# Patch-embedding weight centred as it arrives, variance taken straight from the accumulator, token means added back at the end

## The edit

The embedding weight is centred over its 256 outputs piece by piece on VectorE as it lands (times 256 minus its sum), and the bias is centred too, its mean by a small product inside the first embedding. The squares of the first half are then taken by ScalarE straight from the accumulator; the two copies into `h` go to VectorE, behind the squares and ahead of the decay preparation. `mean1` and `deviation(0, c)` are gone. Weights land by SyncE's queue and patches by ScalarE's, the other way round from before. The token means of the embedding are computed by two groups of six products in banks of their own, where `warm_wkv` stood, stored in the memory of `x_lo`, and added to the output means by one more product with `ident` each. `WARM` goes from 9 to 7 products, `WARM_WKV` from 28 in three groups to 9.

```diff
-WARM = 9
-WARM_WKV = (12, 8, 8)
+WARM = 7
+WARM_WKV = 9
...
+        wtok_mean = ffn_lo[:, 0, :].bitcast(fp32).rearrange("p (k n) -> p k n", k=PK)
+        hmean = x_lo[:, :, :, :].rearrange("p c b t -> p (c b t)").bitcast(fp32).rearrange("p (c t) -> p c t", c=CH)
...
@@ scalar
+            for k in range(PK):
+                act.wait_ge(wtok_sum_ready, k + 1)
+                act.activation(wtok_mean[:, k, :], mean_w[:, :], ACT.Copy, scale=wtok_sum[:, k:k + 1])\
+                    .then_inc(wtok_mean_ready, 1)
...
             def square(n, c):
-                if (n, c) in HALVED:
+                if (n, c) == (0, 0):
+                    for b in range(FB):
+                        act.wait_ge(tok_done, b + 1)
+                        act.activation(sq[:, 0, b, :], bank(TOKB[0] + b), ACT.Square, bias=tok_c[:, b:b + 1],
+                                       scale=1.0 / D).then_inc((sq_half_ready, sq_ready)[b], 1)
...
+            def hmean_out(c):
+                act.wait_ge(hmean_done, c + 1)
+                act.activation(hmean[:, c, :], bank(HMEANB[c]), ACT.Identity, bias=tok_mean[:, 0:1])\
+                    .then_inc(hmean_ready, 1)
...
-            embed(0, 0)
             square(0, 0)
             rstd(0, 0)
...
             soft_neg(0)
+            hmean_out(0)
+            hmean_out(1)
             sigmoid_out(0, 0)
...
@@ vector
+            def centre_weights(j):
+                dve.wait_ge(dma["in_wtok%d" % j], 16)
+                dve.tensor_reduce(wtok_sum[:, j:j + 1], wtok[:, j, :], AX.X, ALU.add).then_inc(wtok_sum_ready, 1)
+                dve.wait_ge(wtok_sum_ready, j + 1)
+                dve.tensor_scalar(wtok[:, j, :], wtok[:, j, :], float(D), wtok_sum[:, j:j + 1], ALU.mult, ALU.subtract)\
+                    .then_inc(wtok_ready, 1)
...
+            for j in range(PK):
+                centre_weights(j)
+            centre_bias()
+            dve.wait_ge(tok_c_ready, 1)
+            dve.wait_ge(sq_half_ready, 1)
+            embed(0, 0)
+            dve.wait_ge(sq_ready, 1)
+            embed(0, 1)
             dve.wait_ge(const_ready, 8)
...
             dve.wait_ge(wseg_ready, 1 + FB)
-            embed(0, 1)
-            deviation(0, 0)
             normalise(0, 0)
...
             out_centre()
-            deviation(0, 1)
             maxima(0)
...
+                dve.wait_ge(omean_done, c + 1)
                 dve.tensor_tensor(cols(x_lo, c), cols(x_q, c), cols(x_hi, c), ALU.subtract).then_inc(xlo_ready, 1)
...
@@ tensor
             def embed_first():
                 for k in range(PK):
...
+                    if k == 5:
+                        bias_mean()
+                    pe.wait_ge(wtok_ready, k + 1)
+                    pe.wait_ge(dma["in_patch0_%d" % k], 16)
...
             def warm_wkv():
-                warm(WARM_WKV[0], 6)
-                pe.wait_ge(weight_ready, 1)
-                warm(WARM_WKV[1], 6)
                 pe.wait_ge(den_ready, 1)
-                warm(WARM_WKV[2], 6)
+                warm(WARM_WKV, 6)
...
             def out_means(c):
...
-                    last = pe.matmul(bank(OMB[c]), wo_mean[:, k, :], tmp[:, c, k, :],
-                                     start=(k == 0), stop=(k == FB - 1))
-                last.then_inc(omean_done, 1)
+                    pe.matmul(bank(OMB[c]), wo_mean[:, k, :], tmp[:, c, k, :], start=(k == 0), stop=False)
+                if c == 0:
+                    spread_maxima(0)
+                pe.matmul(bank(OMB[c]), ident[:, :], hmean[:, c, :], start=False, stop=True).then_inc(omean_done, 1)
...
-            warm(9, 7)
+            warm(WARM, 7)
             embed_first()
-            mean1(0)
-            embed(1, 0, 0, 3)
+            embed(1, 0, 0, 1)
             half_var(0, 0)
-            embed(1, 0, 3, 6)
+            embed(1, 0, 1, 6)
             embed(1, 1, 0, 6)
-            mean1(1)
             key_head(0)
             value_head(0)
             var1()
             receptance_head(0, 0)
             receptance_head(0, 1)
+            embed_mean(0)
+            embed_mean(1)
             warm_wkv()
             key_head(1)
...
             out_means(0)
-            spread_maxima(0)
             out_means(1)
```

More of the change, by code:

```diff
@@ L92, in build @@
         mean_w = sb("mean_w", P, P)
+        wtok_sum = sb("wtok_sum", P, PK)
+        tok_c = sb("tok_c", P, FB)
+        tok_mean = sb("tok_mean", P, 1)
         eps1 = sb("eps1", P, 1)
@@ L176, in build @@
         wo_sum_ready, wo_shift_ready = sem("wo_sum_ready"), sem("wo_shift_ready")
+        wtok_sum_ready, wtok_ready, wtok_mean_ready = sem("wtok_sum_ready"), sem("wtok_ready"), sem("wtok_mean_ready")
+        tok_mean_done, tok_mean_ready, tok_c_ready = sem("tok_mean_done"), sem("tok_mean_ready"), sem("tok_c_ready")
+        hmean_done, hmean_ready = sem("hmean_done"), sem("hmean_ready")
         wo_mean_ready, wo_ready = sem("wo_mean_ready"), sem("wo_ready")
@@ L248, in twice @@
             return ap.unsqueeze(1).to_broadcast([P, FB, CT])
-        TOKB, MEAN1, VAR1 = (0, 2), (4, 6), (6, 7)
+        TOKB, VAR1 = (0, 2), (6, 7)
+        TOKMB, HMEANB = 5, (0, 1)
         KB, VB, RB = (0, 6), (2, 0), (4, 2)
@@ L256, in build @@
         OMB = (7, 3)
-        MEAN, VAR = (MEAN1, None, MEAN3), (VAR1, VAR2, VAR3)
+        VAR = (VAR1, VAR2, VAR3)
         HALVED = ((0, 0), (1, 0), (2, 1))
@@ L267, in _ @@
             for j in range(PIECES):
-                sp.dma_start(patches[:, 0, j, :], patches_d[:, 0, j, :]).then_inc(dma["in_patch0_%d" % j], 16)
+                sp.dma_start(wtok[:, j, :], wtok_d[:, j, :]).then_inc(dma["in_wtok%d" % j], 16)
             sp.wait_ge(dma["in_patch0_1"], 16)
@@ L361, in _ @@
             for j in range(PIECES):
-                act.dma_start(wtok[:, j, :], wtok_d[:, j, :]).then_inc(dma["in_wtok%d" % j], 16)
+                act.dma_start(patches[:, 0, j, :], patches_d[:, 0, j, :]).then_inc(dma["in_patch0_%d" % j], 16)
             act.dma_start(vecs[:, :, :], vecs_d).then_inc(dma["in_vecs"], 16)
             act.preload_act_table_set("natural_log_exp_and_others")
+            act.wait_ge(const_ready, 3)
+            for k in range(PK):
+                act.wait_ge(wtok_sum_ready, k + 1)
+                act.activation(wtok_mean[:, k, :], mean_w[:, :], ACT.Copy, scale=wtok_sum[:, k:k + 1])\
+                    .then_inc(wtok_mean_ready, 1)
@@ L365, in _ @@
             act.wait_ge(dma["in_vecs"], 16)
             act.activation(wneg[:, :], decay, ACT.Exp).then_inc(wneg_ready, 1)
-            act.wait_ge(const_ready, 3)
+            act.wait_ge(tok_c_ready, 1)
             def embed(c, b):
                 act.wait_ge(tok_done, FB * c + b + 1)
-                act.activation(h[:, c, b, :], bank(TOKB[c] + b), ACT.Identity,
-                               bias=tok_b[:, b:b + 1]).then_inc(h_ready, 1)
+                act.activation(h[:, c, b, :], bank(TOKB[c] + b), ACT.Identity, bias=tok_c[:, b:b + 1],
+                               scale=1.0 / D).then_inc(h_ready, 1)
@@ L374, in square @@
             def square(n, c):
-                if (n, c) in HALVED:
-                    act.wait_ge(dev_half_ready, HALVED.index((n, c)) + 1)
+                if (n, c) == (0, 0):
[3 more added lines that the diff above has]
+                                       scale=1.0 / D).then_inc((sq_half_ready, sq_ready)[b], 1)
+                elif n == 0:
+                    act.wait_ge(h_ready, FB)
+                    act.activation(cols(sq, c), cols(h, c), ACT.Square).then_inc(sq_ready, 1)
+                elif (n, c) in HALVED:
+                    act.wait_ge(dev_half_ready, HALVED.index((n, c)))
@@ L377, in square @@
                     act.activation(sq[:, c, 0, :], dev[:, c, 0, :], ACT.Square).then_inc(sq_half_ready, 1)
-                    act.wait_ge(dev_ready, CH * n + c + 1)
+                    act.wait_ge(dev_ready, CH * (n - 1) + c + 1)
                     act.activation(sq[:, c, 1, :], dev[:, c, 1, :], ACT.Square).then_inc(sq_ready, 1)
                 else:
-                    act.wait_ge(dev_ready, CH * n + c + 1)
+                    act.wait_ge(dev_ready, CH * (n - 1) + c + 1)
                     act.activation(cols(sq, c), cols(dev, c), ACT.Square).then_inc(sq_ready, 1)
@@ L680, in embed, with centre_bias, deviation @@
                 dve.wait_ge(tok_done, FB * c + b + 1)
-                dve.tensor_scalar(h[:, c, b, :], bank(TOKB[c] + b), tok_b[:, b:b + 1], None,
+                dve.tensor_scalar(h[:, c, b, :], bank(TOKB[c] + b), 1.0 / D, tok_c[:, b:b + 1], ALU.mult,
                                   ALU.add).then_inc(h_dve_ready, 1)
[L684 to L687, removed]
+            def centre_weights(j):
[4 more added lines that the diff above has]
+                    .then_inc(wtok_ready, 1)
+            def centre_bias():
+                dve.wait_ge(tok_mean_done, 1)
+                dve.tensor_copy(tok_mean[:, :], ps[:, TOKMB, 0:1]).then_inc(tok_mean_ready, 1)
+                dve.wait_ge(tok_mean_ready, 1)
```

(66 more changed lines are left out.)

## What the kernel has to compute

```python
def _layernorm(x, axis=-1, eps=1e-05):
    m = jnp.mean(x, axis=axis, keepdims=True)
    v = jnp.var(x, axis=axis, keepdims=True)
    return (x - m) / jnp.sqrt(v + eps)
# 16 images of 36 tokens: 576 tokens, 768 inputs each, 256 channels
h = patches @ W.T + b                      # patch embedding
h = h + attn(_layernorm(h))                # RWKV block; it starts with x -> x, layer_norm(x)
h = h + ffn(_layernorm(h))                 # quantised gated FFN: x is rounded by its overall maximum
```

## Where the time went without the edit

| | before |
|---|---|
| time, median of 3 (lowest to highest) | 149.99 us (149.82 to 150.02) |
| the profiled execution's own time / its span | 150.37 / 148.6 us |
| busy: PE, VectorE, ScalarE, GpSimd | 130.5, 119.2, 81.5, 23.7 us |
| ScalarE, first half: two logarithms, one exponential | 0.50, 0.49, 0.68 us |
| VectorE: copy of 288 columns out of the accumulator | 0.52 us |
| VectorE: sum over 512 columns (`wo_sum`), rescale of 288 columns (`wseg`) | 0.68, 0.33 us |
| VectorE: decay preparation (`floor`, `wneg`, `wseg`), start to end | 8.11 to 9.92 us |

### One profiled run, no edit

How to read it: one execution, slowest core, us unless ns; L and a number is a source line. 1 busy time by engine, 2 the same in 40 slices (tenths; PEclk the granted TensorE clock), 3 DMA queues, 4 the chain that set the end, 5 groups by cost and what they waited for, 6 DMA issues and landing times.

```text
span 148.6 us, 1980 instructions
## 1 busy us (share of the span) xinstructions
PE 130.5 (88%) x691; PEld 103.5 (70%) x691; DVE 119.2 (80%) x214; ACT 81.5 (55%) x157; POOL 23.7 (16%) x47
## 2 busy tenths in 40 slices
PE   6999989997699899999999998999999047399992
PEld 6876757896478577777777776778786037298771
DVE  0043498999999999689999969995568997998973
ACT  0303633784536868780478128966678585914400
POOL 3000000000000000000000000100059996852000
PEclk9999999999999999999999999999999955557999
DMA  4999992000000000000000000000000000000004
GB/s 146 350 392 421 422 415 99 4 0 0 0 2 0 0 7 0 0 0 0 0 0 4 0 0 0 0 0 4 0 0 2 0 0 4 0 0 0 0 0 159
DMA packets 4040, 9.03 MB, mean 61 GB/s; under 512 B 576, under 2 KB 2624, under 8 KB 3776
## 3 DMA queue, kind: packets, MB, share of 16 engines
q1 hardware_dynamic: 3024, 8.13, 14.2%
q10 hardware_dynamic: 1008, 0.80, 1.7%
HBM read 8.34 MB, written 0.59 MB: 60 GB/s over the span
## 4 chain that ended last, share of the span: by engine, by line
PE 62%; DVE 23%; issue 5%; POOL 5%; ACT 4%; POOLq 0%; DVEq 0%; ACTq 0%
PE ps L1051 16%; PE ps L1231 10%; PE ps L1142 7%; PE ps L1313 4%; PE ps L1308 4%; PE ps L1309 4%; PE ps L1069 4%; PE ps L1060 4%; DVE mx L989 3%; PE ps L1156 2%; DVE arena L981 2%; DVE mx L965 1%; DVE arena L729 1%; PE ps L1188 1%; DVE arena L736 1%
## 5 line engine op out<-in xcount | busy, mean ns | idle before, releaser
L1142 PE MATMUL ps<-mean_w 128*128 128x128 f32 x136 | 22.4, 334 | 5.8 <-POOL arena L347 2.5
L1142 PEld LDWEIGHTS ps<-mean_w 128*128 128x128 f32 x136 | 21.4, 245 | 7.0 <-POOL arena L347 2.9
L1051 PE MATMUL ps<-xk,wkey 128*128 128x288 f32 x64 | 16.1, 407 | 0.0
L1231 PE MATMUL ps<-front,wval 128*128 128x288 f32 x64 | 16.0, 406 | 0.0
L1051 PEld LDWEIGHTS ps<-xk,wkey 128*128 128x128 f32 x64 | 12.1, 190 | 3.6 <-issue 0.4
L1231 PEld LDWEIGHTS ps<-front,wval 128*128 128x128 f32 x64 | 12.2, 190 | 3.4
L578 ACT ACTIVATE arena<-ps,wrow 128x288 f32<-128x288 f32 x24 | 11.5, 497 | 4.3 <-PE ps L1313 4.3
L1308 PE MATMUL ps<-x_hi,ffn_hi 128*128 128x288 f16 x48 | 12.7, 286 | 0.0
L1309 PE MATMUL ps<-x_hi,ffn_lo 128*128 128x288 f16 x48 | 12.7, 286 | 0.0
L477 ACT ACTIVATE front<-ps 128x288 f32<-128x288 f32 x16 | 6.5, 409 | 8.8 <-PE ps L1051 8.6
L1313 PE MATMUL ps<-x_lo,ffn_hi 128*128 128x288 f16 x48 | 9.8, 286 | 0.0
(11 more groups left out here) (168 smaller groups left out, 310.3 us busy)
## 6 DMA issues: line engine op xcount, KB each, us to landing
wkey<-wkey_dram SPq DMA_DIRECT2D x1, 1024.0 KB, 10.7
wval<-wval_dram SPq DMA_DIRECT2D x1, 1024.0 KB, 12.6
front<-patches_dram SPq DMA_DIRECT2D x6, 144.0 KB, 4.0
front<-patches_dram SPq DMA_DIRECT2D x1, 864.0 KB, 6.3
front<-wtok_dram ACTq DMA_DIRECT2D x6, 128.0 KB, 4.2
ffn_raw<-wgate_dram SPq DMA_DIRECT2D x1, 768.0 KB, 8.4
ffn_raw<-wup_dram SPq DMA_DIRECT2D x1, 768.0 KB, 14.0
ffn_raw<-wdown_dram SPq DMA_DIRECT2D x1, 768.0 KB, 15.3
```

Of the source, the lines that this page charges most:

```text
L1051: last = pe.matmul(dst, w[:, k, m * P:(m + 1) * P], src[:, c, k, :], start=(k == 0), stop=(k == blocks - 1))
L1142: pe.matmul(ps[:, b, 0:P], mean_w[:, :], mean_w[:, :], start=True, stop=True)
L1231: last = pe.matmul(bank(VALB[c] + m), wval[:, k, m * P:(m + 1) * P], hidden[:, k, c * CT:(c + 1) * CT], start=(k == 0), stop=(k == HK - 1))
```

## Timing with the edit

Run time went down by 1.2%.

The changed kernel takes 148.18 us (median of 8 executions, 147.84 to 149.16) where the kernel before, measured with it, takes 149.91 us (8 executions, 149.11 to 150.42). The ratio is 0.9883, with a 95% interval of 0.9854 to 0.9912: 1.3 to 2.2 us faster, 1.73 us by the medians. The forecast was 149.0 us, range 148.1 to 150.6.

The account below looks back on a forecast made before the run. The start was taken as a ladder between engines up to the first normalisation, then VectorE sets the pace from 24.66 us until 49 us, TensorE after. Sum: 150.0 - 1.75 + 0.8 = 149.0 us, range 148.1 to 150.6.

Parts of the forecast that it names:

- The chain behind the embedding: From first embedding's end T to first normalisation: three ScalarE steps end near T + 2.9 us, normalisation at 15.1, not 17.0.
- The gain travels on: From normalisation to first scan: scan at about 22.9 us, 1.75 us gained; the embedding's mean products cost nothing.
- The give-back: Between spreading of the maximum and first gate product: two more passes per output mean, 0.75 to 1.0 us given back.
- The end of the embedding: First embedding on TensorE: starts near 5.2 us, takes 6.34 plus about 0.4 us for the bias mean, ends at 12.0 to 12.1.
- The way to a slower kernel: TensorE's start: embedding at half rate for some 3 us or more, T 1.5 to 2 us later, 150.6 us; slower 0.17.

## Review

### Why the prediction was right

The main cause of the gain is the shorter chain from the end of the first embedding to the first normalisation: 5.56 us in the kernel before, 3.18 us after, 2.38 us less. With copy, mean product, deviation and the late place of the variance product put back on centred weights, the stretch measured 5.62 us and the kernel took 151.02 us, 1.0050 of the time of the kernel before (1.0018 to 1.0083) where the full change takes 0.9883 of it: about 2.5 us for this chain alone, of which the stretch accounts for 2.44.

Times in us, one profiled execution each:

| kernel | first embedding, start | end | first normalisation | stretch |
|---|---|---|---|---|
| before | 5.13 | 11.47 | 17.03 | 5.56 |
| before, 7 idle products | 4.23 | 10.22 | 15.78 | 5.56 |
| after | 4.28 | 11.05 | 14.23 | 3.18 |
| after, 9 idle products | 5.13 | 11.85 | 15.03 | 3.18 |
| after, late means not added | 4.41 | 12.11 | 15.29 | 3.18 |
| after, squares from the copy | 4.28 | 11.98 | 15.71 | 3.73 |
| after, variance product late | 4.41 | 11.76 | 15.91 | 4.15 |
| after, whole chain back | 4.28 | 11.33 | 16.95 | 5.62 |

The stretch repeats to the hundredth where the chain is the same, and the end of the embedding does not. Point by point:

- **The chain behind the embedding.** The prediction put the normalisation 3.05 us behind the end of the embedding (15.1 - 12.05); it is 3.18 us. It saw rightly that VectorE's copies and decay preparation, newly behind the embedding, would end at about the same time as ScalarE's three steps: they ended at 13.88 and 14.14 us. Of the 2.38 us, 0.97 is the variance product's earlier place and about 0.55 the square straight from the accumulator, by the two kernels that undo one of them; the rest, some 0.9, is put down to the mean and the deviation without a run of its own. The shares hold in this order only: in the kernel before, the squares ended at 14.26 us and the variance product started at 14.22, so an earlier place would have given little there.
- **The gain travels on.** The first scan (21.80 instead of 24.66 us) and the late spreading of the maximum (91.60 instead of 94.46 us) are earlier by the same 2.86 us. The means of the embedding, 5.98 us of TensorE, cost nothing where idle products had stood.
- **The give-back.** The two products that add the token means back, ahead of the first gate product of the FFN, were priced at 0.8 us of delay. They measured 0.93 us at the first gate product and 0.61 us at the end of the gate stage, because TensorE had a little slack before. Without them the stage took 11.12 us again instead of 11.74.
- **The end of the embedding, the mis-sized term.** It was put at 12.0 to 12.1 us, 0.6 later than before, and this is the main reason why the forecast of 1.0 us was less than the 1.73 measured. The start was put at 5.2 us, as before: the first weight piece was to land at about 4.4 us, by the median of the six, and to be centred near 5.1. The first piece was there at 3.37 us and centred at 4.18, and the embedding started at 4.28 us, before the last idle products had drained. Its length was put at 6.34 us plus 0.4 for the bias mean; it was 6.72 us with nine idle products and 6.77 to 7.70 us with seven, where more of the first passes ran slowly (last section). It ended at 11.05, 11.33, 11.76, 11.98 and 12.11 us in the five profiled kernels with centred weights and seven idle products. With the middle one, 11.76, it is 0.3 us later than the 11.47 of the kernel before, and the sum becomes 2.38 - 0.3 - 0.61 = 1.5 us, inside the measured 1.3 to 2.2.
- **The way to a slower kernel.** It said that the embedding had run at the fast rate from its beginning, and that with two idle products fewer it might run at half rate for 3 us or more and end 1.5 to 2 us later. The first is not quite so: its first two passes took 687 and 521 ns, the others 406. The second happens in part: the slow stretch lasted 0.2 to 2.4 us in those five profiles (0.7 in the kernel before). Slow passes start 0.48 us apart, fast ones 0.24, so at most 1.2 us is lost, against a start 0.7 to 0.85 us earlier, and the latest end was 12.11 us, 0.64 later than before. In the times, seven idle products in place of nine on the kernel before gave 0.9982 (0.9948 to 1.0016), and nine in place of seven on the kernel after gave a ratio to before of 0.9822 (0.9762 to 0.9883) on another chip, against 0.9883. The shorter warm-up is no part of the gain that could be shown.

Two profiles alone would have told it wrongly: their spans differ by 2.8 us, the medians by 1.73. 0.42 us of the difference is that this execution's embedding ended early, and 0.5 us that the granted clock came back at about 131 us instead of 135 in a stage that the change leaves alone. That return shows in the times of the changed kernel: its two executions with a mean granted clock of 0.941 and 0.942 took 148.85 and 149.16 us, the six with 0.952 to 0.963 took 147.84 to 148.21. In 24 executions of the kernel before it doesn't (15 at 0.942 to 0.943 took 150.00 us on average, 9 at 0.953 to 0.954 took 150.12). Six of eight against nine of 24 had the higher mean clock; whether that is chance or a part of the 1.73 us, no run separates.

### What to carry to other kernels

Where a layer norm follows a product, centring the weight takes mean and deviation off the chain behind it, and the squares can be read from the accumulator; the price is paid while the weights arrive, where another engine was idle, and once more wherever the removed mean has to come back. Put that return where the engine has slack: two small products ahead of a stage that is full for 9 us gave back 0.61 of 2.38 us. And compare a stretch between two events of the same execution, not absolute times of two profiles, when the clock at the start varies.

### What the hardware showed that was not expected

The rate of TensorE's first passes differs between executions of nearly the same program, and the granted clock in the view doesn't tell it: it says 1.00 for both. The window from 4.5 to 7 us, instructions in brackets, in the kernel after:

```profile
4.50:7.00 2.50, 2.50 (x10) 1.00 0.99 307
```

and in the one without the late additions:

```profile
4.50:7.00 2.50, 2.50 (x6) 1.00 1.04 340
```

The shortest, the median and the longest matmul record of the first embedding (ns), in the kernel after and then in the one without the late additions:

```profile
L1125 PE MATMUL ps<-front x24: 406/406/569, 4.3 to 10.6; 128*128 128x288 f32 x24
```

```profile
L1125 PE MATMUL ps<-front x24: 405/407/849, 4.4 to 11.7; 128*128 128x288 f32 x24
```

The 1.00 is not a reading there. The first record of the clock in the trace of the kernel after begins at 4.48 us, in the other at 6.79 us, both at full clock; ahead of it the trace holds no record, and the view counts that time as 1.00. The passes change their rate at that very moment: in the second kernel they start 0.48 us apart from 5.05 to 6.49 us and 0.24 us apart from 6.88 us on. All eight traces agree (us; the slow part runs from the start of the embedding to the first record):

| kernel | start | first clock record | slow part | length of the embedding |
|---|---|---|---|---|
| before, 7 idle products | 4.23 | 4.18 | none | 5.99 |
| before | 5.13 | 5.83 | 0.70 | 6.34 |
| after | 4.28 | 4.48 | 0.20 | 6.77 |
| after, 9 idle products | 5.13 | 5.69 | 0.56 | 6.72 |
| after, whole chain back | 4.28 | 5.38 | 1.10 | 7.05 |
| after, variance product late | 4.41 | 6.08 | 1.67 | 7.35 |
| after, squares from the copy | 4.28 | 6.66 | 2.38 | 7.70 |
| after, late means not added | 4.41 | 6.79 | 2.38 | 7.70 |

The length is 5.99 us plus half of the slow part, plus 0.5 us for the bias mean where the weights are centred. Only the profile of the kernel after needs 0.2 us more; there the ninth pass, at 6.45 us, started late, just behind the third weight piece, which was centred at 6.39. So it is the moment at which the clock rose, and not the landing of the pieces, that moved the end of the embedding from execution to execution. An estimate from these rows: had the clock risen at 5.83 us as in the profile of the kernel before, seven idle products and centred weights would end the embedding at about 11.6 us, 0.1 later than before, and the sum above would be 2.38 - 0.1 - 0.61 = 1.7 us.

The idle passes ahead of the embedding ran at the slow rate too, 239 ns each (3.35 us for 14), where 18 of them took 2.17 us at 31 us, 121 ns each. The Trainium skill, "TensorE: Matmul & The Clock Gate", section "What's actually happening", says that the default state is throttled and that activity releases the throttle. The slow first passes agree with that; why the release came between 4.18 and 6.79 us in like executions stays open.
